# A one-hot segment sum in a graph kernel: each 128-row product as two 64-row products on separate row halves

### What does this kernel compute?

```python
h = maximum(layernorm(x), 0)
x = x + L0(h, edge_attr, (src, dst), ...)          # messages, segment sum by src, two matrix products
h = maximum(layernorm(x), 0)
msgs = edge_weight[:, None] * h[src]
agg = segment_sum(msgs, dst, num_segments=12500)
x = x + where(deg[:, None] > 0, agg, h)
```

### What does the change do?

Each of a fetched tile's 4 products is split into rows 0 to 63 and rows 64 to the end. The first half accumulates in one bank, the second in another. Items alternate between two places in each bank (columns 0 to 63 and 128 to 191). VectorE adds both halves to `aggT`, one after the other. An item's first product now waits until the item before it is added, where it waited for the one before that.

```diff
+        def half_sum(g, half):
+
+            return window_ps[half][:, P * (g % 2):P * (g % 2) + WIN]
...
                 if sum_turn(g) == t - 1:
-                    count += 1
+                    count += 2
                     adds["item", g] = count
...
                     pe.wait_ge(onehot_ready, g + 1)
-                    if g >= 2:
-                        pe.wait_ge(sums_added, adds["item", g - 2])
+                    if g >= 1:
+                        pe.wait_ge(sums_added, adds["item", g - 1])
                     pe.wait_ge(weighted, TILES * (g + 1))
                     for t in range(TILES):
-                        mm = nc.tensor.matmul(agg_ps[b], gathered[0:n, g % SUPERS, t, :], onehot[0:n, b, t, :],
-                                              start=t == 0, stop=t == TILES - 1)
+                        for half, (p0, p1) in enumerate(((0, P // 2), (P // 2, n))):
+                            mm = nc.tensor.matmul(half_sum(g, half), gathered[p0:p1, g % SUPERS, t, :],
+                                                  onehot[p0:p1, b, t, :], start=t == 0, stop=t == TILES - 1)
                     mm.then_inc(agg_done, 1)
...
                     at = bass.ds(group_bases[c], WIN)
-                    added()
-                    nc.vector.tensor_tensor(aggT[:, at], aggT[:, at], agg_ps[g % 2], ALU.add).then_inc(sums_added, 1)
+                    for half in range(2):
+                        added()
+                        nc.vector.tensor_tensor(aggT[:, at], aggT[:, at], half_sum(g, half), ALU.add).then_inc(
+                            sums_added, 1)
```

### What did one profiled run look like?

One profiled execution on the slowest core, in us unless ns is written; L12 is line 12 of the kernel. 1 busy time (PEld: TensorE's weight loads), 2 busy tenths in 40 slices (PEclk: granted clock), 3 DMA queues, 4 the chain that ended last, 5 costly groups with the idle time before them and its releaser, 6 DMA issues. The chain is left out here.

```text
span 3788.2 us, 64961 instructions
## 1 busy us (share of the span) xinstructions
PE 3244.4 (86%) x18853; PEld 2802.7 (74%) x19022; DVE 2568.0 (68%) x8535; ACT 1038.0 (27%) x3595; POOL 2686.6 (71%) x2688
## 2 busy tenths in 40 slices
PE   1776678887788898888878789899999999999998
PEld 1555556776777787777777689788888888888886
DVE  6776766666666666666666679766666666666665
ACT  4111111111111111111111135533333333333332
POOL 0777777777777777777777723377777777777773
PEclk9999998667767767777687799999999999999999
DMA  7899996555555555565565555531121121211113
GB/s 210 260 279 276 273 274 201 165 173 171 165 172 180 178 183 181 183 183 180 182 184 177 160 147 168 145 89 52 51 52 51 51 52 51 52 51 52 51 51 95
DMA packets 317080, 553.95 MB, mean 146 GB/s; under 512 B 64658, under 2 KB 178106, under 8 KB 306573
## 3 DMA queue, kind: packets, MB, share of 16 engines
q10 hardware_dynamic: 74130, 199.08, 19.2%
q1 hardware_dynamic: 160926, 180.16, 15.0%
q0 software_dynamic: 81664, 170.41, 14.9%
HBM read 341.26 MB, written 208.14 MB: 145 GB/s over the span
## 5 line engine op out<-in xcount | busy, mean ns | idle before, releaser
L753 POOL DMA_INDIRECT slots_scratch<-arena x1564 | 1608.4, 1028 | 537.8 <-issue 421.4
L830 POOL DMA_INDIRECT arena<-h_scratch,gather_idx x988 | 989.4, 1001 | 320.7 <-issue 319.8
L897 PE MATMUL psum<-arena 64*128 64x128 f32 x3128 | 651.0, 370 | 92.1 <-issue 79.1
L1253 ACT ACTIVATE arena<-arena 128x512 f32<-128x512 f32 x391 | 246.2, 630 | 1681.9 <-DMA slots_scratch<-arena 1579.6
L897 PEld LDWEIGHTS psum<-arena 64*128 64x128 f32 x3128 | 553.5, 263 | 138.9 <-issue 89.9
L923 PE MATMUL psum<-arena 128*128 128x128 f32 x3332 | 607.7, 353 | 38.3 <-issue 27.0
L923 PEld LDWEIGHTS psum<-arena 128*128 128x128 f32 x3332 | 611.5, 268 | 20.8 <-DVE arena L1654 3.9
L1100 PE MATMUL psum<-late,src_col 128*128 128x272 f32 x2352 | 613.0, 393 | 5.2 <-DVE acc L2071 4.7
L911 PE MATMUL psum<-arena,ones 1*128 1x98 f32 x782 | 233.9, 390 | 294.6 <-DVE arena L1620 263.7
L1100 PEld LDWEIGHTS psum<-late,src_col 128*128 128x128 f32 x2352 | 425.1, 191 | 75.3 <-ACT src_col L1415 4.2
L2037 DVE TENSOR_SCALAR late<-iota,cell_meta 128x544 f32<-128x544 f32 x588 | 346.4, 592 | 184.4 <-PE psum L1100 181.4
(11 more groups left out here) (152 smaller groups left out, 3951.7 us busy)
## 6 DMA issues: line engine op xcount, KB each, us to landing
arena<-in_edge_attr SPq DMA_DIRECT2D x390, 256.0 KB
slots_scratch<-arena ACTq DMA_DIRECT2D x84, 792.0 KB, 8.3
arena<-slots_scratch ACTq DMA_DIRECT2D x98, 396.0 KB
arena<-slots_scratch ACTq DMA_DIRECT2D x196, 198.0 KB
arena<-slots_scratch ACTq DMA_DIRECT2D x98, 330.0 KB
arena<-slots_scratch SPq DMA_DIRECT2D x98, 330.0 KB
slots_scratch<-arena POOLq DMA_INDIRECT x1564
arena<-h_scratch,gather_idx POOLq DMA_INDIRECT x988
```

What stands on the lines that cost most here:

```text
L753: nc.gpsimd.indirect_dma_start(slots_dram[s.store], bass.IndirectOffsetOnAxis(slot_idx[0:n, c, t:t + 1], 0), msg[0:n, c, t, :], None).then ...
L830: nc.gpsimd.indirect_dma_start(gathered[0:n, c, t, :], None, h2_dram, bass.IndirectOffsetOnAxis(gather_idx[0:n, c, t:t + 1], 0)).then_inc( ...
L897: mm = nc.tensor.matmul(gath_ps[b][0:n, t * D:(t + 1) * D], onehotT[0:WIN, b, t, 0:n], hwin[0:WIN, c, :], start=True, stop=True)
```

### How long did it take before?

| | before |
|---|---|
| time, median of 2 runs | 3795.06 us (3791.51 to 3798.6) |
| the profiled execution | 3789.91 us, span 3788.2 us |
| TensorE matmul busy | 3244.4 us (86%) |
| TensorE weight load busy (overlaps the matmuls) | 2802.7 us (74%) |
| VectorE busy | 2568.0 us (68%) |
| GpSimd busy | 2686.6 us (71%) |
| ScalarE busy | 1038.0 us (27%) |

### What happened to the run time?

Change in run time: +1.9%.

| | before | after |
|---|---|---|
| time, median of 2 runs | 3795.06 us | 3866.63 us (3862.8 to 3870.46) |
| the profiled execution's span | 3788.2 us | 3861.0 us |
| TensorE matmul busy | 3244.4 us | 3346.1 us (87%) |
| VectorE busy | 2568.0 us | 2621.3 us (68%) |

The ratio is 1.0189, with a 95% interval of 1.0168 to 1.0209: 71.6 us slower, where 205 us were forecast. The measured time lies inside the stated range of 3830 to 4080 us, but the forecast change is nearly three times the measured one. Both kernels have two runs each, and the interval reaches past 2%.

A forecast was written before the change was run, and what follows sets the result against it. TensorE was taken to bound the last stage, at the pace of its 128-column weight loads. Loads in sequence gave 3795 + 207 = 4002 us, called 4000 us, with a range of 3830 to 4080 us.

The forecast's parts named there:

- TensorE sets the pace, and what a fetched tile gains or loses there goes into the end: Last stage: TensorE busy 297.78 of 300.00 us, so a fetched tile's changed sum goes straight into the end.
- A product of 64 rows is no quicker than one of 128: Fetched tiles' sums on TensorE: halving a product's rows saves nothing, read from an earlier stage's 8 matmuls in 1.16 us.
- Loads of the two halves follow one another, so a fetched tile costs 0.84 us more, 207 us in all: Fetched tiles' weight loads: 8 more in sequence at 0.105 us each, 0.84 us an item over 247 items, 207 us.
- the serial case: Fetched tiles' sums: loads of both halves run in sequence, held likeliest, adding 207 us; slower had chance 0.70.
- Some tenths of a microsecond a tile for passing from whole to half rows and back: TensorE around each fetched tile: changing between whole and half rows costs some tenths of a microsecond an item.
- the sum of 4002 us: Whole kernel: 3795 us plus 207 us for loads in sequence, called 4000 us.
- the case of halves side by side: Fetched tiles: a pair takes one product's time; with next to no changeover cost about 3810 us, within 2%, chance 0.25.
- the upper end of the range: Whole kernel: 4080 us, allowing for changeover costs above the likeliest 4002 us.
- VectorE's second add for each tile, and TensorE's wait for the tile before instead of the one before that, stay hidden: Last stage: about 0.4 us more VectorE time an item should hide in a third idle; the wait should cost little.
- Nothing is removed, so a gain is next to impossible: Fetched tiles' sums: the load pace, not the matmul, limits TensorE, so nothing is removed; faster had chance 0.05.
- within 2%: Whole kernel: the outcome of a time within 2% of the kernel before, chance 0.25.
- the lower end: Whole kernel: 3830 us, allowing for a partial overlap of the two halves.

### Why was the prediction wrong in size and right in direction?

**The main cause.** The changed kernel is 71.6 us slower because TensorE passes from whole-row to half-row products and back for each of 247 fetched tiles, and each passage costs about 0.30 us on the engine that sets the end: 0.09 us more on the way in, where no weight load is sent ahead any more (the load path idles 0.36 us), 0.10 us more from the tile's first pair of matmuls to its second pair, and 0.09 us more on the way out. With a second passage put into every tile, and no product added, the kernel took another 61 us. With the tiles summed two by two, so with half the passages, it was 26 us slower than the same pairing of whole-row products, where the unpaired kernels are 72 us apart. And the kernel before pays the same 0.298 us wherever a product of 57 rows stands between whole-row products (the bfloat16 product that opens each of the last 57 turns), with no fetched tile near, so neither the new banks nor VectorE's second add is behind it.

**TensorE sets the pace, and what a fetched tile gains or loses there goes into the end.** Right. It stays 298.27 of 300.00 us busy at a granted clock of 1.00, the upper of the two levels (2.4 GHz); 0.25 to 0.30 us times 247 items, 62 to 73 us, accounts for the time: the last stage took 65 us longer in the profiled executions.

**A product of 64 rows is no quicker than one of 128.** Right. With both halves' products put on the same 64 rows, matmuls started 0.112 us apart once under way, just as the 128-row ones did before (over a whole item 0.115 against 0.104 us, since the first start is followed by 0.160 us there and by 0.056 us before). The Trainium skill, "TensorE: Matmul & The Clock Gate", section "LDWEIGHTS (loading the stationary operand)", says that a load's time goes by its columns and that one of 32 rows takes what one of 128 does; the trace agrees for 64 rows: a load has a mean of 187 ns with 64 rows after the change and of 191 ns with 128 rows before.

**Loads of the two halves follow one another, so a fetched tile costs 0.84 us more, 207 us in all.** This is the step that failed. The only 64-row products looked at beforehand were those of an earlier stage (8 matmuls in 1.16 us), which all lie on one half; such rows can't show what two halves do, and no row stood behind the choice of the serial case. The changed kernel's matmuls start in pairs 6 ns apart, and a pair takes the 0.112 us of one whole-row matmul. With the products all on one half the kernel took 4078.11 us in one run, 211 us above the changed one: about the 207 us that were forecast, and they never came due. The Trainium skill, "TensorEngine Tiling (Array Packing)", section "Key Properties", says that different tiles can load weights and multiply in parallel; the trace agrees.

**Some tenths of a microsecond a tile for passing from whole to half rows and back.** Right in kind, but at nothing in the sum of 4002 us; it served the case of halves side by side and the upper end of the range, and it is the whole result: 0.30 us a tile. It could have been read from the kernel before, in the turns with a 57-row product (0.748 us against 0.450 us with 128 rows). The case of halves side by side with this price gives 3795 + 247 x 0.3 = 3869 us; 3866.63 us were measured. The Trainium skill, "TensorEngine Tiling (Array Packing)", section "Key Properties", also says that a change of tiling mode drains TensorE. The trace agrees as far as it can: within one mode a matmul starts 0.16 us before the recorded end of the one ahead, at the entry and at the exit only 0.07 us before it (medians). It is not a wait for the recorded end, but those ends are modelled.

**VectorE's second add for each tile, and TensorE's wait for the tile before instead of the one before that, stay hidden.** Right. With these alone, on whole-row products, the kernel took 3792.03 us against 3793.75 us for the kernel before, a ratio of 0.9998 (0.9984 to 1.0011).

**Nothing is removed, so a gain is next to impossible.** Right for this shape: two halves side by side take the time of the one whole product that they replace. Where two tiles were summed back to back, the second added 0.893 us with half rows and with whole rows.

**The chances.** The measured 1.9% falls in "within 2%", which had 0.25 against 0.70 for slower by more, because the serial case was held likeliest; its interval, up to 1.0209, reaches past 2%. That the time lies within 3830 to 4080 us is no merit of the mechanism: the lower end was meant for halves that overlap in part, and they overlap in full.

### What carries over to other kernels?

Splitting a full 128-row product over two row halves could at best have broken even at this size (128 stationary and 64 moving columns, float32), and every passage from whole-row to half-row products and back cost 0.25 to 0.30 us here; keep such products together, or leave them whole. A product that merely ends on fewer rows is such a passage too: by the rows of the kernel before, its 57 products of 57 rows cost about 57 x 0.298 = 17 us. This is an estimate; no run filled them up to whole rows. Whether products of fewer rows run side by side can't be read from rows in which all use the same half, so look for a case with both, or carry the side-by-side case as an equal. And where halves are used, alternate them product by product: with one half's four products first the same work took 3986.16 us (one run) instead of 3866.63 us.

### What did the runs show of the hardware?

- Alternating 64-row products on the two row halves started in pairs 6 ns apart, one pair every 0.112 us; on a single half 0.112 us lay between single starts, after 0.16 us for the first.
- Matmuls on different row halves do not keep the order of issue. With all of one half's eight matmuls issued ahead of the other's, the second half's began at 0.501 us, while three of the first half's were still to start. Behind such an item a product of rows 0 to 56 started ahead of the last three matmuls of rows 64 to 127 that had been issued before it, in all 32 items where the two meet. In the same place the kernel with alternating halves kept the order.
- Passing over costs the same for 16 as for 32 half-row matmuls (0.30 us), and for a single bfloat16 matmul of 57 rows between whole-row ones (0.298 us); it costs 0.25 us where a single whole-row bfloat16 product stood between two half-row stretches.
- The 0.30 us fall in three nearly equal parts: 0.094 us at the entry, 0.10 us between the item's first and second pair of matmuls (0.056 us between the first two of a whole-row item), 0.092 us at the exit. At the entry and at the exit the first load starts together with its matmul instead of 0.23 and 0.11 us ahead.
- Not settled: how much of this is draining and how much is the loads that could not be hidden; no run parts the two. Nor is it known why the last stage began 8 us later in the changed kernel's profiled execution.
